# Two of the three row normalisations of the last stage moved from VectorE to ScalarE

## What was changed

The normalisations to `hid` and to `y_out` become activations on ScalarE, `Identity(scale * x + bias)` with scale and bias per row: the scale is `rstd`, the bias a new small tile `shift`, which VectorE fills with -mean * rstd. The one to `x1` stays on VectorE. On ScalarE the output rows of block n - 2 come after the two activations of tile 2, and `hid` of block n + 1 after those of tile 4. VectorE now waits for the previous `hid` before it overwrites `x1`, which `hid_up` with one given in advance provides.

```diff
+        shift = [sb(f"shift{i}", [P, TT]) for i in range(3)]
+        shifted = [sem(f"shifted{i}") for i in range(3)]
...
-                pe.wait_ge(hid_up, TT * n + TT)
+                pe.wait_ge(hid_up, 1 + TT * n + TT)
...
+            def before_silu(n, f):
+                act.wait_ge(act_up, FC * n + f + 1)
+                act.wait_ge(fc1_mm, 1 + FC * n + f + 1)
+                nc.scalar.activation(tanh[f % 2][:, :], fc1_ps[f % 2][:, :], ACT.Tanh,
+                                     bias=b1_half[:, f:f + 1], scale=0.5).then_inc(pre_up, 1)
+                nc.scalar.activation(y[f % 2][:, :], fc1_ps[f % 2][:, :], ACT.Identity,
+                                     bias=b1[:, f:f + 1]).then_inc(pre_up, 1)
+
+            def normalise(n, k, src, dst, up):
+                act.wait_ge(shifted[k], n + 1)
+                for t in range(TT):
+                    nc.scalar.activation(dst[:, t, :], src[:, t, :], ACT.Identity, bias=shift[k][:, t:t + 1],
+                                         scale=rstd[k][:, t:t + 1]).then_inc(up, 1)
+
             def body(r):
                 n = r.n
-                if r.has(0):
-                    for f in range(FC):
...
+                for f in range(FC):
+                    if r.has(0):
+                        before_silu(n, f)
+                    if f == 2 and r.has(-2):
+                        act.wait_ge(out_stored[r.buf(-2)], 1 + 16 * r.pair(-2))
+                        normalise(n - 2, 2, r3, y_out[r.buf(-2)], y_up)
+                    if f == 4 and r.has(1):
+                        act.wait_ge(ht_mm, 1 + CC * n + CC)
+                        normalise(n + 1, 1, x1, hid, hid_up)
                 if r.has(1):
                     hidden_hi(n + 1)
...
-            def normalise(n, k, src, dst, up):
+            def mean_shift(n, k):
                 dve.wait_ge(pw[k], n + 1)
+                dve.scalar_tensor_tensor(out=shift[k][:, :], in0=mv[k][:, :, 0], scalar=-1.0, in1=rstd[k][:, :],
+                                         op0=ALU.mult, op1=ALU.mult).then_inc(shifted[k], 1)
+
+            def normalise_1(n):
+                dve.wait_ge(pw[0], n + 1)
+                dve.wait_ge(hid_up, 1 + TT * n)
                 for t in range(TT):
-                    dve.tensor_scalar(dst[:, t, :], src[:, t, :], mv[k][:, t, 0:1], rstd[k][:, t:t + 1],
-                                      ALU.subtract, ALU.mult).then_inc(up, 1)
+                    dve.tensor_scalar(x1[:, t, :], r1[:, t, :], mv[0][:, t, 0:1], rstd[0][:, t:t + 1],
+                                      ALU.subtract, ALU.mult).then_inc(x1_up, 1)
...
                 if r.has(1):
                     dve.wait_ge(x1b_up, 1 + n + 1)
-                    normalise(n + 1, 0, r1, x1, x1_up)
+                    normalise_1(n + 1)
+                if r.has(-2):
+                    mean_shift(n - 2, 2)
                 tile(2)
...
                 tile(3)
                 if r.has(1):
-                    dve.wait_ge(ht_mm, 1 + CC * n + CC)
-                    normalise(n + 1, 1, x1, hid, hid_up)
+                    mean_shift(n + 1, 1)
                 tile(4)
-                if r.has(-2):
-                    dve.wait_ge(out_stored[r.buf(-2)], 1 + 16 * r.pair(-2))
-                    normalise(n - 2, 2, r3, y_out[r.buf(-2)], y_up)
                 tile(5)
```

More of the change, by code:

```diff
@@ L813, in _ @@
             sp.sem_inc(sp_begun, 1)
-            for given in (fc1_mm, ht_mm, *out_stored, hlo_up, r1_up, r3_up, x1b_up, y_up):
+            for given in (fc1_mm, ht_mm, *out_stored, hlo_up, r1_up, r3_up, x1b_up, y_up, hid_up):
                 sp.sem_inc(given, 1)
```

## The program it belongs to

```python
def _layernorm(x, axis=-1, eps=1e-05):
    m = jnp.mean(x, axis=axis, keepdims=True)
    v = jnp.var(x, axis=axis, keepdims=True)
    return (x - m) / jnp.sqrt(v + eps)

# attention ends with:  return out @ out_w.T + out_b
# feed-forward:
    mu = jnp.mean(x, axis=-1, keepdims=True)
    var = jnp.mean(jnp.square(x - mu), axis=-1, keepdims=True)
    h = (x - mu) * jax.lax.rsqrt(var + EPS) * ln_gamma + ln_beta
    y = jax.nn.silu(hf @ w1 + fc1_bias)
    z = y @ w2 + fc2_bias
    return residual + 0.5 * z.reshape(residual.shape)
# the layer:
x = _layernorm(x + attention(x))
x = _layernorm(x + feed_forward(x))
```

## Baseline

| what | value |
|---|---|
| time, median of 3 | 4224.58 us (4217.02 to 4227.49) |
| the profiled execution's own time | 4227.69 us |
| its span in the profile | 4225.9 us |
| TensorE busy (PE) | 3946.8 us, 93% |
| VectorE busy (DVE) | 3649.6 us, 86% |
| ScalarE busy (ACT) | 2659.5 us, 63% |
| GpSimd busy (POOL) | 846.1 us, 20% |
| mean granted TensorE clock | 0.959 |

### Its profile

How to read it: one execution, slowest core, us unless ns; L and a number is a source line. 1 busy time by engine, 2 the same in 40 slices (tenths; PEclk the granted TensorE clock), 3 DMA queues, 4 the chain that set the end, 5 groups by cost and what they waited for, 6 DMA issues and landing times. The chain is left out here.

```text
span 4225.9 us, 77942 instructions
## 1 busy us (share of the span) xinstructions
PE 3946.8 (93%) x22952; PEld 2074.1 (49%) x22952; DVE 3649.6 (86%) x4565; ACT 2659.5 (63%) x5027; POOL 846.1 (20%) x535
## 2 busy tenths in 40 slices
PE   7989999999999999999999999999858888888888
PEld 5653333333333333333333333333247777777777
DVE  6658999999999999999999999999569889988897
ACT  3436888888888888888888888888623333333332
POOL 5430000000000000000000000000046666666664
PEclk9988999999999999999999999999878998999899
DMA  7992113104113113112211311411021111111110
GB/s 254 338 295 46 32 40 73 32 28 85 31 31 81 31 31 66 46 32 55 58 31 43 70 31 31 82 31 31 33 78 53 60 59 66 60 59 59 64 60 25
DMA packets 217884, 286.38 MB, mean 68 GB/s; under 512 B 25521, under 2 KB 127921, under 8 KB 217778
## 3 DMA queue, kind: packets, MB, share of 16 engines
q1 hardware_dynamic: 217778, 285.33, 24.1%
HBM read 165.69 MB, written 118.49 MB: 67 GB/s over the span
## 5 line engine op out<-in xcount | busy, mean ns | idle before, releaser
L685 DVE TENSOR_REDUCE half_max<-first_ps 128x2 f32<-128x1024 f32 x2048 | 2412.8, 1221 | 264.2 <-PE first_ps L579 260.4
L660 ACT ACTIVATE probs<-score_ps 128x512 f32<-128x512 f32 x4096 | 2114.9, 603 | 569.3 <-PE score_ps L604 569.3
L604 PE MATMUL score_ps<-q_s,k_s 49*128 49x512 f32 x4096 | 1439.8, 476 | 21.4 <-DMA q_s<-max_row 6.4
L604 PEld LDWEIGHTS score_ps<-q_s,k_s 49*128 49x128 f32 x4096 | 571.6, 185 | 1284.2 <-ACT probs L660 1173.7
L614 PE MATMUL pv_ps<-probs,v_s 128*32 128x512 f32 x8192 | 1099.4, 609 | 0.0
L579 PE MATMUL first_ps<-k_s,q_s 48*128 48x512 f32 x4096 | 905.7, 421 | 20.2 <-PEq L639 12.2
L903 ACT ACTIVATE tanh<-fc_ps,b_half 128x512 f32<-128x512 f32 x256 | 176.2, 688 | 742.3 <-PE fc_ps L855 546.2
L1031 POOL TENSOR_TENSOR num<-num,rden 128x1024 f32<-128x1024 f32 x32 | 78.0, 2439 | 2784.0 <-DMA rden<-rden_d 2784.0
L579 PEld LDWEIGHTS first_ps<-k_s,q_s 48*128 48x128 f32 x4096 | 403.8, 187 | 72.7 <-DVE half_max L685 18.7
L1012 POOL TENSOR_TENSOR a_lo<-act_f,a_hi 128x512 fp32r<-128x512 f32 x256 | 360.3, 1408 | 297.5 <-DVE a_hi L962 297.5
L855 PE MATMUL fc_ps<-h_hi,w_hi 128*128 128x512 f32 x512 | 221.7, 433 | 144.6 <-DVE h_lo L950 141.6
(11 more groups left out here) (84 smaller groups left out, 2984.8 us busy)
## 6 DMA issues: line engine op xcount, KB each, us to landing
q_s<-q_hi_d SPq DMA_DIRECT2D x512, 64.0 KB, 2.1
o_d<-o_sb SPq DMA_DIRECT2D x128, 256.0 KB, 2.0
x_in<-x_in SPq DMA_DIRECT2D x32, 512.0 KB, 5.0
q_hi_d<-q_hi SPq DMA_DIRECT2D x32, 512.0 KB, 3.1
q_lo_d<-q_lo SPq DMA_DIRECT2D x32, 512.0 KB, 4.0
v_d<-v_f SPq DMA_DIRECT2D x32, 512.0 KB, 4.4
k_s<-k_hi_d SPq DMA_DIRECT2D x128, 128.0 KB, 4.3
v_s<-v_d SPq DMA_DIRECT2D x32, 512.0 KB, 6.4
```

The lines of the kernel that those rows point to most:

```text
L604: pe.matmul(bank(s, u)[:, :], k_s[g][at, a, t * P:(t + 1) * P], q_s[g][at, a, :], start=True, stop=True).then_inc(scored, 1)
L660: nc.scalar.activation(probs[s % 2][:, u, :], bank(s, u)[:, :], ACT.Exp).then_inc(exped, 1)
L685: dve.reduce_max(half_max[g % 2][:, :, a * TT + t, keys], first_ps[keys][:, :, :], AX.X)\
```

## Expected

The prediction took VectorE to decide when each last-stage round begins: 4.30 us of wait plus 1.4 us of clock, 5.7 us over some 31 rounds, saves 177 us, giving 4048 us, range 4010 to 4105.

## Measured

The kernel now needs 2.4% less time.

The changed kernel takes 4119.31 us (median; 4117.33 to 4123.64) against 4220.8 us of the kernel before in the same comparison: a ratio of 0.9759, 95% interval 0.9747 to 0.9772, or 101.5 us less. It is faster, as forecast, but by little more than half of the 177 us forecast, and 14 us above the range. The time was saved in the last stage: from the start of its first feed-forward product to the end the profiled executions took 1120.3 us before (3105.62 to 4225.9) and 1021.7 us after (3094.85 to 4116.5).

What follows compares the result with a forecast made beforehand.

Steps and rivals of the forecast that it cites:

- the sign: Whole kernel: predicted faster, with chances faster 0.93, same 0.04, slower 0.03.
- The step that failed: Last stage: with 9.2 us a round off VectorE, `h_lo` is ready when TensorE arrives, saving 4.30 us a round.
- The clock term: TensorE after the `h_lo` wait: lower granted clock loses 2.75 us a round; half counted as regained, 1.4 us.
- The loop's turn: Every fourth round of the last stage (37.81 us) carries a loop turn, whose gap was expected to stay.
- GpSimd as the next wait: Last stage: GpSimd, 21.9 us busy a round, may become the next wait; no time of its own given.
- The fear about ScalarE: In-order ScalarE: a normalisation waiting for its shift delays tanh; at 5 us a round lost, about 4246 us; slower 0.03.
- the 5.4 us allowed: ScalarE, busy 11.12 us a round: eight added activations, each at most 681 ns, add at most 5.4 us.

## Review

### Why the forecast had the sign right and the size wrong

- **Main cause of the outcome.** The two normalisations left VectorE, which shortened TensorE's wait at the round's start for `h_lo`, the low part of the feed-forward input that VectorE writes; this made the kernel 101.5 us faster. It did not make it 177 us faster because 5.6 of the 9.2 us a round that VectorE lost came back in its other instructions: the SiLU product rose from 807 to 1196 ns and the split copy from 671 to 979 ns, standing still behind GpSimd's instructions. With GpSimd's two whole-block additions left out of the changed kernel the product fell to 810 ns and the time to 4022.64 us; with fills of nearly the same length in their place the time was 4055.3 us. The additions left out of the kernel before gave 4139.01 us. So they cost 82.4 us before the change and 96.7 us after it: what stood still behind them was part of the wait that the forecast counted as saved, and the change did not remove it.
- **The step that failed** was that VectorE, 9.2 us shorter a round, would have `h_lo` ready when TensorE arrives, so that the whole wait of 4.30 us a round goes. It took the 9.2 us as work that goes away. In an ordinary round the wait fell only from 4.30 us to between 2.4 and 3.2 us, a gain of 1.1 to 1.9 us. A part of the 9.2 us was itself standing still: in the kernel before, the output normalisation fell from 1171 to 647 ns when the addition beside it was left out. Such time did not go with the instruction; the next instructions of VectorE in the same place took it over.
- **The clock term** had a fair size but was no saving of its own. The forecast added 1.4 of 2.75 us a round for work at the lower granted clock after the wait. TensorE's busy time in an ordinary round did fall, from 29.75 us to 27.44 us (granted clock 1.00) or 28.61 us (0.94). But the two kinds of round are equally long, 31.05 and 30.98 us: where TensorE was faster, it waited longer at the end, 3.15 us for `h_lo` against 2.37 us. The lists of VectorE and GpSimd set the length, so wait and clock together gave 3.0 us a round, where the sum had 4.30 + 1.4 = 5.7 us. Without the two additions TensorE's busy time was 26.92 us at 1.00 in a round of 27.83 us.
- **The loop's turn** was expected to keep its cost. Instead the round with the turn fell most, from 37.81 to 32.78 us. VectorE's idle time there, which the profile puts down to no other engine, fell from 4.8 to 1.8 us a turn (28.9 and 10.8 us in 6); why is not shown. This raised the mean gain from 3.0 to 3.5 us a round ((139.96 - 125.86) / 4), and over 31 rounds that is 109 us, near what was measured. It was luck: without it the forecast would have been further off.
- **GpSimd as the next wait** was named, as one reason to count only half of the clock term, and not priced. It showed when `h_lo` was moved ahead on VectorE: TensorE's wait for it went to nothing, the time stayed at 4118.17 us, and TensorE waited 3.0 us a round for GpSimd's low parts of the SiLU result and for VectorE's residual sum instead. GpSimd and VectorE together end the round.
- **The fear about ScalarE**, that in-order waits for the shift hold back tanh, was real but small: ScalarE waited 43.7 us in 25 rounds for the output shift, and TensorE for ScalarE 5.0 us in all. With the output normalisation moved to the end of ScalarE's round the kernel took 4143.23 us, slower by 24 us, and other waits appeared. The eight activations took 591 to 593 ns each in the records, and ScalarE's busy time rose by 3.8 us a round, under the 5.4 us allowed.

The Trainium skill, page "SBUF — State Buffer", section "Who interferes with whom", states that a VectorE instruction in a 2-port mode, or with two SBUF inputs while a GpSimd instruction reads SBUF, blocks fully against GpSimd, and one with at most one SBUF input outside those modes doesn't. The traces agree: the two-input product took 2.88 us beside an addition and 0.68 us beside a fill, and `h_lo`, with one of its inputs in PSUM, 0.68 us beside an addition as without one. The copy, 1.52 us beside a fill, agrees if it ran in a 2-port mode; no run here shows its mode.

What stays open: how much of the 24 us of the run with the late output normalisation comes from the shift alone, and where the other half of the 5.6 us comes from. Without the two additions in either kernel, product and copy still grew by 2.7 us a round. GpSimd's third whole-block instruction, a multiplication (`num`), and its subtractions for the low parts remain there and could cause it in the same way; no run left them out.

### What to carry to other kernels

Before pricing work moved off an engine, look at whether its duration is work: compare the same instruction's shortest and longest records (here 398 to 2485 ns for one shape of `y_out`), and see what runs on GpSimd at that time. Time spent standing still stayed with the list here and fell on the next instruction. Where VectorE and GpSimd ended a round together, what shortened it was less GpSimd reading in that stretch (3.2 us a round from two additions), not a new order of VectorE's list (4118.17 us against 4119.31). And where TensorE does not set the length of a round, do not add what a better clock gives it to what a shorter wait gives: rounds at 1.00 and at 0.94 took 31.05 and 30.98 us.

### What the runs showed of the hardware

- Which VectorE instructions a GpSimd instruction stopped depended on both: a product with two inputs in SBUF was stopped by a GpSimd addition (2.88 us for 0.68 us of work) and not by a fill (0.68 us); a copy from SBUF to SBUF was stopped by a GpSimd subtraction (1.37 us for 0.43 us of work) and by a fill (1.52 us); an instruction with one input in PSUM was left alone (`h_lo`, 673 to 679 ns in the changed kernel).
- The stop is no sharing: in the rows looked at, the stopped instruction ended 0.3 to 0.6 us after the GpSimd instruction, however long that one was, and its whole wait is in its recorded duration and not in the idle columns.
- After a wait of 0.9 us a round in place of 4.30 us, TensorE's granted clock stayed at 1.00 through a whole round, and the round needed 26.92 us of TensorE in place of 29.75. The wait alone does not decide it: in the changed kernel, after waits of 3.17 and 3.15 us, the granted clock was 1.00 in the next 4.00 us of one round and 0.68 in those of the following one.
